# A graph kernel's prologue written as one hand-made order for every engine, in place of peeled loop slots

**Profile.** The page is one execution under the profiler, slowest core; times in us unless marked ns, Lnnn a source line. Parts: engine busy times, 40 slices in busy tenths (PEclk is TensorE's granted clock), DMA queues, the critical chain, the costliest instruction groups (busy, mean ns, idle before and its releaser), DMA issues.

```text
span 445.7 us, 9699 instructions
## 1 busy us (share of the span) xinstructions
PE 417.5 (94%) x3116; PEld 398.6 (89%) x3116; DVE 411.0 (92%) x1088; ACT 325.7 (73%) x704; POOL 374.8 (84%) x705
## 2 busy tenths in 40 slices
PE   0689999999999999999999999999999999999982
PEld 0668999999999999999999999999999999999971
DVE  0578899999999999999999999999999999999996
ACT  2465666887788877877888778878787788776733
POOL 2636888999998999999999999999999999987643
PEclk9989999999999999999999999999999999999997
DMA  7922222320233333212233332122333532000002
GB/s 200 233 38 63 61 59 61 67 76 26 66 79 83 83 83 83 67 48 55 78 83 83 83 83 78 45 64 61 83 83 83 93 97 57 19 24 25 27 22 94
DMA packets 62904, 32.23 MB, mean 72 GB/s; under 512 B 36512, under 2 KB 62240, under 8 KB 62880
## 3 DMA queue, kind: packets, MB, share of 16 engines
q1 hardware_dynamic: 62592, 31.67, 29.1%
q10 hardware_dynamic: 288, 0.26, 0.2%
HBM read 19.33 MB, written 8.39 MB: 62 GB/s over the span
## 4 chain that ended last, share of the span: by engine, by line
PE 81%; DVE 6%; issue 1%; POOL 1%; ACT 0%; POOLq 0%; DVEq 0%
PE ps L868 75%; PE ps L932 6%; PE ps L949 1%; DVE vlo L613 0%; DVE xb L627 0%; DVE a_pre L648 0%; DVE zlo L594 0%; DVE y L601 0%; DVE z L734 0%; DVE xdlo L655 0%; DVE z L748 0%; DVE bn_o L637 0%; DVE bn_v L624 0%; DVE bn_v L757 0%; ACT out_t L451 0%
## 5 line engine op out<-in xcount | busy, mean ns | idle before, releaser
L382 POOL TENSOR_TENSOR hwlo<-hw,hwhi 128x512 fp32r<-128x512 f32 x31 | 47.0, 1515 | 9.9 <-ACT hwhi L468 9.9
L341 POOL TENSOR_TENSOR res<-x,th 128x512 f32<-128x512 f32 x31 | 40.6, 1311 | 5.6 <-ACT th L440 5.6
L458 ACT ACTIVATE x<-y,nb_y,rs_y 128x256 f32<-128x256 f32 x60 | 32.8, 594 | 13.1 <-POOL nb_y L331 13.1
L386 POOL TENSOR_TENSOR xlo<-x_t,xhi 128x512 fp32r<-128x512 f32 x32 | 42.2, 1318 | 0.0
L868 PE MATMUL ps<-HBhi,HT 128*128 128x258 f32 x128 | 26.8, 292 | 15.0 <-POOL HBlo L361 12.5
L613 DVE TENSOR_TENSOR vlo<-ps,vhi 128x512 fp32r<-128x512 f32 x64 | 40.6, 675 | 0.0
L868 PE MATMUL ps<-W1hi,uhi 128*128 128x512 f32 x128 | 40.4, 397 | 0.0
L868 PE MATMUL ps<-W1lo,uhi 128*128 128x512 f32 x128 | 40.3, 396 | 0.0
L868 PE MATMUL ps<-Ghi,vhi 128*128 128x256 f32 x248 | 39.3, 280 | 1.1 <-DVE vlo L613 1.1
L868 PE MATMUL ps<-W1hi,ulo 128*128 128x512 f32 x128 | 40.0, 393 | 0.0
L868 PE MATMUL ps<-Glo,vhi 128*128 128x256 f32 x248 | 39.6, 282 | 0.0
(11 more groups left out here) (172 smaller groups left out, 1558.5 us busy)
## 6 DMA issues: line engine op xcount, KB each, us to landing
adj_t<-in_adj_dram SPq DMA_DIRECT2D x32, 256.0 KB, 2.7
x_t<-in_x_dram SPq DMA_DIRECT2D x32, 256.0 KB, 3.0
out_dram<-out_t SPq DMA_DIRECT2D x30, 256.0 KB, 2.4
wd_t<-in_adj_dram SPq DMA_DIRECT2D x64, 1.0 KB, 2.2
z<-in_L_gnn_W_dram SPq DMA_DIRECT2D x2, 512.0 KB, 5.4
HTb<-Hb SPq DMA_TRANSPOSE x32, 3.1
b_b<-in_L_gnn_b_dram SPq DMA_DIRECT2D x2, 256.0 KB, 5.6
x<-in_L_gnn_gamma_dram SPq DMA_DIRECT2D x1, 256.0 KB, 5.6
```

The source lines that it names most:

```text
L341: nc.gpsimd.tensor_tensor(res[:, j2], x1[:, j], th[:, j2], ALU.add).then_inc(g_res, 1)
L382: nc.gpsimd.tensor_tensor(hwlo[:, j2], hw[:, j2], hwhi[:, j2].bitcast(F32), ALU.subtract).then_inc(g_w, 1)
L386: nc.gpsimd.tensor_tensor(xlo[:, j2], x_t[:, j], xhi[:, j2].bitcast(F32), ALU.subtract).then_inc(g_x, 1)
L458: last = nc.scalar.activation(x1[:, j, c], y[:, j2, c], ACT.Identity, bias=nb_y[:, j2, c:c + 1], scale=rs_y[:, j2, c:c + 1])
```

**Starting point.**

| what | before |
|---|---|
| median of three runs | 447.17 us |
| profiled execution, its own time | 447.51 us |
| span of the profiled execution | 445.7 us |
| TensorE busy (share of span) | 417.5 us (94%) |
| VectorE busy | 411.0 us (92%) |
| GpSimd busy | 374.8 us (84%) |
| ScalarE busy | 325.7 us (73%) |
| TensorE busy in the first 45 us | 27.4 us |
| mean granted TensorE clock | 0.991 |

**Computes.**

```python
def hypergraph_conv(x, adj, W, b):
    H = (adj != 0).astype(x.dtype)
    w = adj.reshape(N, -1)[:, :C]
    xw = jnp.einsum('ncd,hd->nch', x, W)
    Dn = jnp.einsum('nce,ne->nc', H, w);  Dn = jnp.where(Dn > 0, 1.0 / Dn, 0.0)
    Be = H.sum(axis=1);                   Be = jnp.where(Be > 0, 1.0 / Be, 0.0)
    m = Be[:, :, None] * jnp.einsum('nce,nch->neh', H, xw)
    return Dn[:, :, None] * jnp.einsum('nce,neh->nch', H, m) + b
...
h = jax.nn.relu(hypergraph_conv(x, adj, W1, b1))
h = layer_norm(h, gamma, beta)
x1 = _layernorm(x + hypergraph_conv(h, adj, W2, b2) + x)
...
A = jnp.maximum((x_adj != 0), eye); deg = A.sum(axis=-1)
norm = dinv[..., :, None] * A * dinv[..., None, :]
out = _layernorm(x1 + jnp.tanh(norm @ (x1 @ W) + b))
```

**Change tried.** All engines get a hand-written list of stages for the prologue, and the slots begin at t = 1 (at t = 3 on TensorE). The stage bodies become functions; their content is the same. The first two H are transposed by TensorE in bf16 into PSUM, not by the DMA; gamma, beta and b1 are loaded as single rows on ScalarE's queue and spread over the partitions by a product with a row of ones; G's products are formed before the first U, and W1 is transposed after it, into banks 6 and 7. b2 is loaded once and not twice. W's low part moves from VectorE to GpSimd. Loads are ordered anew.

```diff
-        b2_b = sb("b2_b", [P, CT, D])
+        b2_b = sb("b2_b", [P, D])
+        rows = sb("rows", [1, 3, DH])
+        ones_row = sb("ones_row", [1, P])
...
+            load_adj(0, 0)
+            load_wd(0, 0)
+            sp.dma_start(W2n, W2.rearrange("(t p) d -> p t d", p=P)).then_inc(s_w2, 16)
+            load_x(0, 0)
+            load_adj(1, 1)
+            sp.dma_start(W1n, W1.rearrange("(t p) d -> p t d", p=P)).then_inc(s_w1, 16)
+            load_wd(1, 1)
+            load_x(1, 1)
+            load_adj(2, 2)
+            load_wd(2, 2)
+            load_rest()
+            sp.wait_ge(v_h, 3)
+            turn_h(2, 0)
+            load_x(2, 2)
+            load_adj(3, 3)
+            load_wd(3, 3)
+            load_x(3, 3)
+            sp.wait_ge(v_h, 4)
+            turn_h(3, 1)
...
+            run_slots(sp, slot, 1, LAST - 2)
...
+            high_wc(0, 0, 0)
+            invert_counts(0, 0)
+            low_be(0, 0, 0)
+            low_hb(0, 0, 0)
+            low_x(0, 0, 0)
+            power_scalars(0, 0, 0)
+            mask_dn(0, 0, 0)
+            high_wc(1, 1, 1)
+            invert_counts(1, 1)
+            low_x(1, 1, 1)
+            low_be(1, 1, 1)
+            low_hb(1, 1, 1)
...
+            run_slots(pool, slot, 1, LG - 1)
...
+            load_rows()
+            widen_first_h(0)
+            scale_hb(0, 0, 0)
+            copy_b1()
+            high_x(0, 0, 0)
+            high_s(0, 0)
+            g_high()
+            widen_first_h(1)
+            high_x(1, 1, 1)
+            high_u(0, 0)
+            w1_high()
+            copy_bw()
+            scale_hb(1, 1, 1)
+            high_x(2, 2, 0)
+            widen_h(2, 2, 0)
+            relu(0, 0, 1)
+            relu(0, 0, 0)
...
+            run_slots(act, slot, 1, LG - 1)
...
+            clear_h(0, 0, 0)
+            products(Gn, gamma_b, g_sum, 1)
+            centre_g()
+            clear_h(1, 1, 1)
+            products(Bn, beta_b, b_sum, 2)
+            low_s(0, 0)
+            scalars(0, 0)
+            spread_b()
+            g_low()
+            low_u(0, 0)
+            clear_h(2, 2, 0)
+            w1_low()
+            one_diagonal(0, 0)
+            dve.wait_ge(b1_in, 1)
+            bias_z(0, 0, 0, 1)
...
+            run_slots(dve, slot, 1, LG - 1)
...
+            def turn_first_h(g):
+
+                pe.wait_ge(v_h, g + 1)
+                for e in range(CT):
+                    for c in range(CT):
+                        last = nc.tensor.transpose(psHT[:, e * C + c * P:e * C + (c + 1) * P], Hb[:, g, e, c],
+                                                   ident_bf[:])
+                last.then_inc(p_ht, 1)
+
+            def spread_row(q, bank):
+                nc.tensor.matmul(ps[:, bank], ones_row[:], rows[:, q], start=True, stop=True).then_inc(r_ps, 1)
...
+            pe.wait_ge(s_id, 11)
+            turn_first_h(0)
+            pe.wait_ge(s_rows, 3 * 16)
+            spread_row(1, GAMMA_BANK)
+            spread_row(2, BETA_BANK)
+            spread_row(0, B1_BANK)
+            form_s(0, 0, 0)
+            transpose_g()
+            pe.wait_ge(a_ht, 1)
+            turn_first_h(1)
+            pe.wait_ge(b1_in, 1)
+            form_u(0, 0, 0)
+            pe.wait_ge(gb_n, 2)
+            transpose_w1()
+            pe.wait_ge(a_ht, 2)
+            spread_beta()
+            pe.wait_ge(w1_lo, 1)
+            form_r(0, 0, 1)
+            pe.wait_ge(bw_in, 1)
+            form_r(0, 0, 0)
+            form_s(1, 1, 1)
+            turn_v(0, 0)
+            form_u(1, 1, 1)
+            pe.wait_ge(gg_lo, 1)
+            form_w(0, 0)
+            form_r(1, 1, 1)
+            form_r(1, 1, 0)
+            form_s(2, 2, 0)
+            form_y(0, 0, 0)
+            turn_v(1, 1)
+            form_u(2, 2, 0)
+            form_w(1, 1)
+            form_s(3, 3, 1)
...
+            run_slots(pe, slot, 3, LG + 1)
```

More of the change, by code:

```diff
@@ L53, in live, with run_slots @@
         return not isinstance(t, int) or 0 <= t + off < NG
-    def once(t, at, step):
-        if isinstance(t, int) and t == at:
-            step()
     def once_at(t, at):
         return isinstance(t, int) and t == at
-    def run_slots(eng, slot, last):
-        for t in range(FIRST, LOOP_FROM):
+    def run_slots(eng, slot, first, last):
+        for t in range(first, LOOP_FROM):
             slot(t, t % UNROLL)
@@ L83, in turned @@
     def turned(g, j2):
-        return (g - j2) * 8 + 16
+        return (g - j2) * 8
     ctx = ExitStack()
@@ L350, in o_scale, with low_be, low_hb @@
                 nc.gpsimd.tensor_tensor(nb_o[:, j2], nm_o[:, j2], rs_o[:, j2], ALU.mult).then_inc(g_nbo, 1)
+            def low_be(g, j, j2):
+                pool.wait_ge(g_behi, g + 1)
+                nc.gpsimd.tensor_tensor(HBlo[:, j2, :, C], wd_t[:, j, 0], HBhi[:, j2, :, C].bitcast(F32), ALU.subtract)
+                nc.gpsimd.tensor_tensor(Belo[:, j2], Be[:, j2], Behi[:, j2].bitcast(F32), ALU.subtract).then_inc(g_belo, 1)
+            def low_hb(g, j, j2):
+                pool.wait_ge(g_belo, g + 1)
+                nc.gpsimd.tensor_tensor(HBlo[:, j2, :, 0:C], HT[:, j].bitcast(F32),
+                                        Belo[:, j2].unsqueeze(2).to_broadcast([P, CT, C]), ALU.mult).then_inc(g_hb, 1)
@@ new lines, in power_scalars, with high_wc, mask_dn @@
+            def power_scalars(g, j, j2):
+                pool.wait_ge(v_sc, g + 1)
+                nc.gpsimd.tensor_tensor(sc[:, j], sc_in[:, j2], half_pow[:], ALU.pow).then_inc(g_sc, 1)
+            def high_wc(g, j, j2):
+                pool.wait_ge(s_wd[j], 2 * loaded(g, j))
+                nc.gpsimd.tensor_tensor(HBhi[:, j2, :, C], wd_t[:, j, 0], ones_sq[:, 0:CT], ALU.mult).then_inc(g_wc, 1)
+            def mask_dn(g, j, j2):
+                pool.wait_ge(g_sc, g + 1)
+                nc.gpsimd.tensor_tensor(Dn[:, j], sc[:, j, 0:2], sc_mask[:, j2], ALU.mult).then_inc(g_dn, 1)
@@ L352, in slot, with low_w @@
+            def low_w():
+                pool.wait_ge(ww_hi, 1)
+                nc.gpsimd.tensor_tensor(Wlo[:], Wn[:], Whi[:].bitcast(F32), ALU.subtract).then_inc(ww_lo, 1)
             def slot(t, k):
                 if live(t, 2):
[L354 to L362, removed]
+                    low_be(t + 2, (k + 2) % 4, k % 2)
+                    low_hb(t + 2, (k + 2) % 4, k % 2)
                 if live(t, -1):
@@ L391, in slot @@
                 if live(t, 3):
[L392 to L400, removed]
+                    invert_counts(t + 3, (k + 1) % 2)
+            high_wc(0, 0, 0)
[10 more added lines that the diff above has]
+            low_hb(1, 1, 1)
+            high_wc(2, 2, 0)
+            low_x(2, 2, 0)
+            invert_counts(2, 0)
+            power_scalars(1, 1, 1)
+            v_scale(0, 0)
+            mask_dn(1, 1, 1)
+            low_be(2, 2, 0)
+            low_hb(2, 2, 0)
+            high_wc(3, 3, 1)
+            invert_counts(3, 1)
+            low_hw(0, 0)
+            low_w()
+            run_slots(pool, slot, 1, LG - 1)
             v_scale(LG, LJ2)
@@ L418, in _, with load_rows, widen_first_h, copy_b1 @@
         def _(act):
+            def load_rows():
+                for q, vec in ((1, gamma), (2, beta), (0, b1)):
+                    nc.scalar.dma_start(rows[:, q], vec.rearrange("(o h) -> o h", o=1)).then_inc(s_rows, 16)
+            def widen_first_h(g):
+                act.wait_ge(p_ht, g + 1)
+                for e in range(CT):
+                    last = nc.scalar.activation(HT[:, g, e], psHT[:, e * C:(e + 1) * C], ACT.Copy,
+                                                accum_out=cnt[:, g, e:e + 1])
+                last.then_inc(a_ht, 1)
+            def copy_b1():
+                act.wait_ge(r_ps, 3)
+                nc.scalar.copy(b1_b[:], ps[:, B1_BANK]).then_inc(b1_in, 1)
             def w1_high():
                 act.wait_ge(w1_ps, 1)
[L421 to L425, removed]
+                nc.scalar.copy(W1hi[:], ps[:, W1_BANK[0]:W1_BANK[0] + 2, 0:DH]).then_inc(w1_hi, 1)
+            def g_high():
                 act.wait_ge(g_ps, 1)
@@ L428, in g_w_high, with copy_bw, w_high, high_s @@
                     "p t c -> p (t c)")).then_inc(gg_hi, 1)
+            def copy_bw():
                 act.wait_ge(b_ps, 1)
                 nc.scalar.copy(bW_b[:], ps[:, B_BANK, 0:D]).then_inc(bw_in, 1)
+            def w_high():
+                act.wait_ge(s_wb, 3 * 16)
+                nc.scalar.copy(Whi[:], Wn[:]).then_inc(ww_hi, 1)
+            def high_s(g, j):
+                act.wait_ge(p_s, g + 1)
+                nc.scalar.copy(Shi[:, j], ps[:, S_BANK[0]:S_BANK[0] + 2, 0:C]).then_inc(a_s, 1)
+            def relu(g, j2, half):
+                act.wait_ge((v_z0, v_z1)[half], g + 1)
+                nc.scalar.activation(v[:, j2, half], z[:, j2, half], ACT.Relu).then_inc((a_relu0, a_relu1)[half], 1)
+            def widen_h(g, j, j2):
+                act.wait_ge(s_ht[j2], turned(g, j2))
+                for e in range(CT):
```

(188 more changed lines are left out.)

231 lines of the change are left out of this document (96 added, 135 removed).

**After the run.** About level: a run takes 0.38% less time than it did.

The changed kernel takes 445.82 us (median of 7, 444.77 to 446.33) against 447.18 us (median of 7, 445.81 to 447.71). The ratio is 0.9962, with a 95% interval of 0.9946 to 0.9978: faster, by 1.4 us (0.30%) by the medians and by 0.38%, or 1.7 us, by the ratio, which compares runs made beside each other. The direction was as forecast; the size was a fifth to a quarter of the 6.5 us forecast, and the time lies above the stated range.

The account below looks back on a forecast made before the run. Bound by TensorE's start, not its work. Gains of 9 us (first S 3, waits 4, clock 2) less 2.5 us of new waits gave 6.5 us net: 440.6 us, between 436.8 and 445.0.

Parts of the forecast that it names:

- What the prologue gives back moves the end by nearly as much: From 43.80 us TensorE runs back to back on the chain that ends last, so the 6.5 us net arrives in full.
- The first S about 3 us sooner: Prologue: four TensorE transposes, about 1 us, replace the first H's DMA transpose, so the first S starts about 3 us sooner.
- The rank-one products for gamma, beta and b1 cost little, as they go where TensorE waited: TensorE's early prologue: these products fill waiting time, so they cost little and start the clock earlier; no separate size given.
- 4 us of waits filled, by W1's transposes, graph 0's R and graph 1's S: TensorE's 2.5 us wait before graph 1's S and 1.5 us before v's transposes get filled: 4 us at best.
- 2.5 us charged for new waits, R's for W1's parts and the relu's for graph 2's DMA transpose: Loss: R waits for W1hi and W1lo, ScalarE for graph 2's transpose before graph 0's relu; 2.5 us for both.
- 2 us of lower clock regained: TensorE's early work: of about 4 us lost to the lower clock, 2 us counted as regained.
- The strongest way to the other side: One fixed order chains waits, ScalarE behind late transposes, G's and W1's splits behind: 449 us; slower by over 0.3%: 0.06.

**Why the prediction was right on the direction and wrong on the size.**

The main cause of the small gain: TensorE's waits behind the first S were not filled but moved, and the largest new one, 2.98 us for graph 0's relu at 26.8 us, came from SyncE's list. SyncE, which issues the loads, held the loads of graph 2's x and graph 3's adj back behind graph 2's DMA transpose, to 20.0 us and later, and ScalarE and VectorE have stages that read them ahead of graph 0's relu and z. With those loads issued ahead of the transpose, and nothing else changed, the wait fell to 0.54 us and the kernel went from 0.9962 to 0.9924 of the time before, a second gain of 1.7 us, as much as the whole change had brought by the same measure.

The forecast was 6.5 us; at graph 1's product with G, from where on both kernels take the same time, the lead was 1.33. Of the 5.2 us between them 0.7 lie in the first S (3 us forecast, 2.30 measured), 2.9 in the waits (4 us filled less 2.5 us of new ones, so 1.5 us less idle time forecast; 1.37 us more measured) and 1.6 in the clock (2 us forecast, 0.40 measured).

- **What the prologue gives back moves the end by nearly as much.** Right. From graph 1's product with G to the end the kernel took 401.9 us before and 402.0 after, and 402.2 with the loads moved ahead. A lead of 1.33 us there became 1.2 us of span and 1.4 us of time.
- **The first S about 3 us sooner.** Mis-sized: 2.3 us. The turn of H by TensorE went as forecast (0.58 us against an estimate of 1), and S's last operand, GpSimd's low part of the scaled H, was ready at 8.63 us, 3.9 us sooner than before. But S started at 10.21.
- **The rank-one products for gamma, beta and b1 cost little, as they go where TensorE waited.** This step failed. Three products of 512 columns in f32 took 5.48 us, from 4.80 to 10.28 us; the gap that they were put in ended at 8.63. With one in place of three (beta and b1 left out) the first S started at 8.61 us and the time fell by 1.4 us. The profile before had no row for this price: its products of 512 columns are of the rounded type f32r, and at the low clock a pair of them started 0.85 us after the pair before it (23.48 after 22.63 us), so at that price three would have taken 1.3 us. A plain f32 product appears as two instructions, and each of them took 0.91 us here. The Trainium skill, "FP8 and Floating Point Precision", section "TensorE Precision Notes", says that a true f32 product makes four passes through the array. The trace agrees: 5.48 us by three is 1.83 us a product, 4.3 times the 0.43 us (half of 0.85) of one product in the rounded type at the low clock.
- **4 us of waits filled, by W1's transposes, graph 0's R and graph 1's S.** Failed. The 2.5 us wait ahead of graph 1's S did go, and 2.39 us for W1's low part came in its place, ahead of R, because W1's transposes, its high part and its low part (1.03, 1.01 and 1.21 us on three engines in turn) now stand behind the first U. VectorE's H of graph 2 stands ahead of the low part and kept it back by about 0.5 us of this: W1's high part was ready at 18.02 us, and the low part began at 18.54. No run took the wait for W1's low part away: in the runs that filled it with unread products R started no sooner for that. The 1.5 us relu wait grew to 2.98, though graph 1's S did stand in front of it. All idle time of TensorE between the first S and graph 1's product with G went up, from 5.10 to 6.47 us.
- **2.5 us charged for new waits, R's for W1's parts and the relu's for graph 2's DMA transpose.** Mis-sized: the two came to 2.39 + 2.98 = 5.37 us. The prediction saw ScalarE's wait for graph 2's transpose; it did not follow SyncE's list to the loads behind that transpose, nor see that VectorE's second z stands behind graph 3's H.
- **2 us of lower clock regained.** Mis-sized: the work of that stretch took 0.40 us less. The prediction had the rank-one products start the clock earlier. They did not: TensorE worked without a gap from 4.29 us on, and the first S and G's transposes behind them still ran at the low level. By the spacing of the products the high level came at about 14.6 us, 4.4 us after the first S; with one rank-one product in place of three it came at about 12.0, 3.4 us after the first S, and before the change at about 17.9, 5.4 us after it. Why is not shown. The early start did help a little (graph 0's U in 1.9 us instead of 2.5), but the relu pause brought the low level back, with a granted clock of 0.55 from 28.1 to 31.9 us. With the pause filled by unread products it stayed at 1.00, and the kernel's time moved by 0.3 us, inside the uncertainty. The Trainium skill, "TensorE: Matmul & The Clock Gate", section "Part 1: The HAM clock gate (the "warmup" mystery)", calls the throttled level the default, which activity releases. The trace agrees in so far as the low level came behind the pause of 2.98 us; the 5.48 us of rank-one products were not followed by the high one.
- **The strongest way to the other side**, one fixed order that chains waits, for 449 us, was the right mechanism, smaller than feared: the one chain that was untied had taken 1.7 us, and not by a slow transpose but by loads issued late behind it. The splits of W1 made R wait 2.39 us, but stood behind no transpose by DMA.

With the loads first, one rank-one product (beta and b1 left out) and the pause ahead of R filled with unread products, the kernel took 0.9876 of the time before, 5.5 us less. So these three delays, all on TensorE's chain, account for 3.8 of the 5.2 us between forecast and result. The remainder is not isolated. The likeliest places are the wait for W1's low part, filled there with 2.2 us of products that nobody reads, and the wait of 1.0 us for the low part of graph 1's v.

**What to carry to other kernels.**

When a prologue is written by hand, each engine's list has to be read against the arrival of every input, that of the issuing engine first: a load is as late as the slowest wait that stands ahead of it in its own list, and an engine that waits for the data of a later graph holds the earlier graph behind it. Put loads that wait for nothing ahead of any issue that waits, and when a stage is moved later, follow its readers: with ScalarE's widening of graph 2's H moved behind graph 0's relu, on top of the new load order, TensorE's relu wait stayed at 0.5 us, a wait of 2.4 us for graph 0's v came in, and the kernel was 0.5% slower than with the load order alone. Work put into an idle gap is free only as far as the gap is longer than the work, so price it from a row of the same type and clock level, and where there is no such row, take the price as unknown.

**What the runs showed of the hardware.**

- Pauses of 2.1 to 3 us on TensorE were followed by the 1.2 GHz level in some traces and not in others. After 2.98 us the granted clock was 0.55 for 3.8 us. After 2.47 us, with one rank-one product, it was 0.58 for 4.1 us; after 2.47 us in the kernel before it was 0.57 from 21 to 25 us. With the loads first and the relu ahead of the widening it fell to 0.55 after 2.77 us and to 0.50 after 2.40. After 2.39 us in the kernel after, 2.32 us with the loads first and 2.10 us with the relu wait filled, it stayed at 1.00.
- The scatter of the executions differs with such pauses, but not by a simple count of them: 1.2 us over four executions with the loads first, 0.3 us over five with the pause ahead of R filled too, 0.2 us over four with the relu wait filled and the pause ahead of R left.
- In the kernel after TensorE worked without a gap from 4.29 us on, 5.48 us of it on the rank-one products, and the spacing of the high level came only at 14.6 us (start, us, what; 0.24 us between pairs of 256 columns where the low level has 0.43):

```profile
14.19 0.71 PE L1035 MATMUL ps<-Shi,xhi 128*128 128x256 f32 x2
14.75 0.40 PE L1035 MATMUL ps<-Slo,xhi 128*128 128x256 f32 x2
14.98 0.40 PE L1035 MATMUL ps<-Shi,xlo 128*128 128x256 f32 x2
```

- The view by stretches shows a granted clock of 1.00 from 4.8 to 14.5 us in the kernel after, where the products run at the spacing of the low level (258 columns every 0.215 us, against 0.12 us later). Ahead of the first fall of the clock, the level has to be read from the durations in these traces.
